# External attention with batch norm on one core: the constant's matmul widened to 128 partitions, and the second pass's transfers issued in fours

## The chip, the core and the metric

One NeuronCore of a Trainium2 chip runs the kernel. The metric is the device time of one execution in microseconds. The kernel before took 1776.95 us (median of 3 runs, 1775.78 to 1778.45).

## What is computed

The reference, cut to what matters (B, H, W, C = 16, 64, 64, 512; K = 128; f32 in and out; 65536 tokens):

```python
def _gn(v, G=32, eps=1e-5):                 # group norm over the image
    g = v.reshape(B_, H_, W_, G, C_ // G)
    m, s = mean(g, axis=(1, 2, 4)), var(g, axis=(1, 2, 4))
    return ((g - m) / sqrt(s + eps)).reshape(v.shape)

def conv(x):                                # x is _gn of the input
    q = einsum('bhwc,dc->bhwd', x, Wq) + bq
    attn = einsum('bnc,kc->bnk', q.reshape(b, h * w, c), Mk)
    attn = softmax(attn, axis=1)            # over the tokens of an image
    attn = attn / (EPS_L1 + attn.sum(axis=2, keepdims=True))
    out = einsum('bnk,ck->bnc', attn, Mv) + bv
    mean, var = out.mean(axis=(0, 1)), out.var(axis=(0, 1))
    out = (out - mean) * rsqrt(var + EPS_BN) * gamma + beta
    out = out.reshape(b, h, w, c) + x
    return where(out > 0, out, 0.2 * out)

result = x + conv(_gn(x))
```

## The kernel before

The 65536 tokens are 128 tiles (NS) of 512 tokens, 8 tiles (SB) to an image. The kernel has two passes. The first reads x, gathers the statistics of both norms, computes the attention of each tile and spills it to device memory (attn_spill, 256 KiB a tile). The second, with which the change deals, starts near 845 us. It reads x and attn again, applies the folded weights, adds x twice, with the leaky step between, and stores the result.

In the second pass the 512 channels are dealt with in two ways. Channels 0 to 255 are made in channel layout: `channel_side(i, c)` transposes x on TensorE (L628) and adds three products of the split weights and the split attention (L631 to L633) in the same bank; ScalarE evicts it with scale, bias and leak (L764), and `turn_back(i, h)` transposes it back to token layout (L612). Channels 256 to 511 are made in token layout: `token_side(i, h)` makes for each of its two groups of 128 tokens three products of 256 columns (L600, L601, L602), and a fourth (L603) that adds the batch's constant: the stationary operand `neg_ones` and the moving operand `Trow` have two rows, the high and the low part of the constant. h is the half of the tile (0 or 1).

After `token_side(i, h)` VectorE adds the scaled x (`add_x`, L1026; the scaled x is made by GpSimd at L414), ScalarE applies the leak (`leaky`, L770), and VectorE adds x to both channel halves in one instruction and puts the result in the ring (`finish`, L1032). That releases `y_ready[h]`. `token_side(i + 1, h)` waits for it, as the bank is the same. VectorE's order in iteration i is: add_x(i, 0), finish(i-1, 1), finish(i, 0), split_attn(i+2) (L1019), add_x(i, 1). TensorE's order in iteration i is: token_side(i-1, 1), turn_back(i-1, 1), channel_side(i+1, 0), token_side(i, 0), turn_back(i, 0), channel_side(i+1, 1), `turn_attn(i+2)` (L588: the four transposes of an attention tile), and once an image the next image's weights, rows and constants.

All transfers are issued by the sync engine (SP) on one queue. x and y share a ring of 12 tiles (X_SLOTS) of 1 MiB. attn has 8 slots (A2_SLOTS), filled with tiles 0 to 7 before the second pass, whose x tiles 0 to 11 were loaded at the end of the first. In the loop of L313, with GROUP = 1, SP waits until tile g is finished, stores it (L319), loads x of tile g + 8 where that is 12 or more (L324), and loads attn of tile g + 8 (L329).

The constant of an image is made by `constants(b)` on TensorE (L580), copied by ScalarE (`copy_constants`, L751) and split by VectorE (`split_constants`, L1014). Before the second pass's loop ScalarE makes `neg_ones` from two rows of ones (L772).

Of the kernel before, what the change touches and what calls it, by code (L numbers as in the profile page):

```python
# [5 lines left out]
P = 128  # L6
F32 = mybir.dt.float32
F32R = mybir.dt.float32r
ALU = mybir.AluOpType
ACT = mybir.ActivationFunctionType  # L10
# [20 lines left out]
X_SLOTS = 12  # L31
A2_SLOTS = 8
X2_AHEAD = 8
GROUP = 1

CM = 2

# [1 line left out]
def gated_attention_kernel(nc, x, Wq, bq, Mk, Mv, bv, gamma, beta, out):  # L39
# [9 lines left out]
    CC = CM * P  # L49
# [7 lines left out]
    with ExitStack() as ctx:  # L57
        def sb(name, shape, dt=F32):
            return ctx.enter_context(nc.sbuf_tensor(name, shape, dt))

        def sem(name):
            return ctx.enter_context(nc.semaphore(name))
# [9 lines left out]
        ident = sb("ident", [P, P])  # L72
        ones = sb("ones", [P, P])
# [62 lines left out]
        r_bc = sb("r_bc", [P, 2, CC])  # L136
        Tpair = sb("Tpair", [P, 2, CM])
        Trow_hi = sb("Trow_hi", [2, CC], F32R)
        Trow = sb("Trow", [2, 2, CC], F32R)
        neg_ones = sb("neg_ones", [2, P], F32R)  # L140

        xs = stage[:, :, :].rearrange("p s (j c) -> p s j c", j=4)
        zs = stage[:, 0, :].rearrange("p (s c n) -> p s c n", s=2, c=CM)
# [19 lines left out]
        aux_b = ps[:, 6, :]  # L163
# [78 lines left out]
        r_bc_ready = sem("r_bc_ready")  # L242
        Trow_hi_ready = sem("Trow_hi_ready")
        Trow_ready = sem("Trow_ready")
        neg_ones_ready = sem("neg_ones_ready")
        xr_ready = sem("xr_ready")
        q_filled = sem("q_filled")
        z_ready = sem("z_ready")
# [4 lines left out]
        y_ready = [sem(f"y_ready{h}") for h in range(2)]  # L253

        def tile_at(s, lag):

            return s - lag if 0 <= s - lag < NS else None

        def batch_at(s, r):

            n = s - SB + 1 - r
            return n // SB if n >= 0 and n % SB == 0 and n // SB < B else None
# [16 lines left out]
        @block.sync  # L279
        def _(sp):  # L280
            sp.dma_start(stage[:, 0, :], x_st[0]).then_inc(x_loaded[0], 16)
            sp.dma_start(MkS, Mk).then_inc(mk_loaded, 16)
            for n, v in enumerate((bq, bv, gamma, beta)):
                sp.dma_start(vecs[CH * n:CH * n + CH, :], v.rearrange("(c p) -> c p", p=P)).then_inc(vecs_loaded, 16)
            sp.dma_start(MvS0, Mv.rearrange("(c p) k -> p c k", p=P)).then_inc(mv_loaded, 16)
            for i in range(1, STAGE):
                if i == 2:
                    sp.dma_start(WqS, Wq.rearrange("(d p) c -> p d c", p=P)).then_inc(wq_loaded, 16)
                sp.dma_start(stage[:, i, :], x_st[i]).then_inc(x_loaded[i], 16)

            for s in range(STEPS):
                n = tile_at(s, LAG_NORM)
                if n is not None:
                    sp.wait_ge(attn_ready, n + 1)
                    sp.dma_start(attn_dram[n], attn[:, n % ATTN_SLOTS, :]).then_inc(attn_spilled[n % ATTN_SLOTS], 16)
                n = s + STAGE
                if n < NS:
                    sp.wait_ge(xt_ready, 2 * (n - STAGE + 1))
                    sp.dma_start(stage[:, n % STAGE, :], x_st[n]).then_inc(x_loaded[n % STAGE], 16)
                n = tile_at(s, LAG_LOGITS)  # L300
                if n is not None and n >= NS - X_SLOTS:
                    sp.wait_ge(logits_ready, n + 1)
                    i = n % X_SLOTS
                    sp.dma_start(ring[:, i, :], x_st[i]).then_inc(x2_loaded[i], 16)

            for q, sem_q in enumerate(attn_spilled):
                sp.wait_ge(sem_q, 16 * ((NS - q + ATTN_SLOTS - 1) // ATTN_SLOTS))
            sp.wait_ge(turned, NS)
            sp.dma_start(MvC[:, :, :], Mv.rearrange("(c p) k -> p c k", p=P)).then_inc(mv2_loaded, 16)
            for i in range(A2_SLOTS):  # L310
                sp.dma_start(attn2[:, i, :], attn_dram[i]).then_inc(attn2_loaded[i], 16)

            for g in range(0, NS, GROUP):  # L313

                for i in range(g, g + GROUP):
                    q = i % X_SLOTS
                    for h in range(2):
                        sp.wait_ge(y_ready[h], i + 1)
                    sp.dma_start(y_st[i], ring[:, q, :]).then_inc(y_stored[q], 16)  # L319
                for n in range(g + X2_AHEAD, g + X2_AHEAD + GROUP):  # L320
                    if X_SLOTS <= n < NS:
                        q = n % X_SLOTS
                        sp.wait_ge(y_stored[q], 16 * (n // X_SLOTS))
                        sp.dma_start(ring[:, q, :], x_st[n]).then_inc(x2_loaded[q], 16)  # L324
                for n in range(g + A2_SLOTS, g + A2_SLOTS + GROUP):
                    if n < NS:
                        q = n % A2_SLOTS
                        sp.wait_ge(attnT_ready, n - A2_SLOTS + 1)
                        sp.dma_start(attn2[:, q, :], attn_dram[n]).then_inc(attn2_loaded[q], 16)  # L329
            for q in range(X_SLOTS):  # L330
                sp.wait_ge(y_stored[q], 16 * ((NS - q + X_SLOTS - 1) // X_SLOTS))
# [341 lines left out]
        def _(act):  # L673
            for s in range(STEPS):
                n = tile_at(s, LAG_EXP)
                if n is not None:
                    b, g, q = n // SB, n % SB, n % SOFT
# [19 lines left out]
                b = batch_at(s, 2)  # L697
                if b is not None:
# [5 lines left out]
                    for c in range(XSPLIT):  # L704
                        ins = act.activation(A_hl[:, b % 2, 0, c, :], AT[:, CH - XSPLIT + c, :], ACT.Identity,
                                             scale=rstd[:, b, CH - XSPLIT + c:CH - XSPLIT + c + 1])
# [3 lines left out]
                if n is not None and n % SB == 0:  # L710
                    b = n // SB
# [37 lines left out]
            def copy_constants(b):  # L749
                act.wait_ge(T_psum, b + 1)  # L750
                act.activation(Trow_hi[:, :], aux_b[0:2, 0:CC], ACT.Copy).then_inc(Trow_hi_ready, 1)  # L751

            def copy_attnT(i):
                act.wait_ge(attnT_ready, i + 1)
                if i >= 3:
                    act.wait_ge(tok_filled[1], i - 2)
                act.activation(attnT_hi[:, i % 3, :], turn2_b, ACT.Copy).then_inc(attnT_hi_ready, 1)

            def evict(i, c):
                b = i // SB  # L760
                act.wait_ge(q_filled, CM * i + c + 1)
                if c == 0 and i >= 2:
                    act.wait_ge(turned_back, 2 * i - 2)
                act.activation(zs[:, i % 2, c, :], q_b[:, c, :], ACT.Prelu, bias=Tcol[:, b, c:c + 1],  # L764
                               scale=rstd[:, b, c:c + 1], alpha=LEAK).then_inc(z_ready, 1)
# [3 lines left out]
                act.wait_ge(tok_summed[h], i + 1)  # L769
                act.activation(bank, bank, ACT.Prelu, alpha=LEAK).then_inc(tok_leaky[h], 1)  # L770

            act.activation(neg_ones[:, :], ones[0:2, :], ACT.Identity, scale=-1.0).then_inc(neg_ones_ready, 1)  # L772
            act.wait_ge(Wt_psum, 1)
            act.activation(Wt_hi[:, :], q_b[:, 0, 0:CC], ACT.Copy).then_inc(Wt_hi_ready, 1)
            copy_weights(0)
# [1 line left out]
            copy_rows(0)  # L777
            copy_attnT(1)
            copy_constants(0)
            evict(0, 0)  # L780
            evict(0, 1)
            evict(1, 0)
            for i in range(NS):
                b = i // SB
# [17 lines left out]
        def _(dve):  # L802
# [52 lines left out]
            for s in range(STEPS):  # L855
# [6 lines left out]
                if n is not None and n % SB == 0:  # L862
                    b = n // SB
# [25 lines left out]
                b = batch_at(s, 1)  # L889
                if b is not None:  # L890
                    group_spread(b)
                b = batch_at(s, 2)
# [3 lines left out]
                if n is not None and n % SB == 0:  # L896
                    b = n // SB
# [14 lines left out]
                if n is not None:  # L912
                    b, g = n // SB, n % SB
# [3 lines left out]
                b = batch_at(s, 0)  # L917
# [7 lines left out]
                b = batch_at(s, 1)  # L925
# [3 lines left out]
                b = batch_at(s, 3)  # L929
# [62 lines left out]
            def split_token_weights():  # L992
                dve.wait_ge(Wt_hi_ready, 1)
                dve.tensor_tensor(Wt_lo[:, :], q_b[:, 0, 0:CC], Wt_hi[:, :], ALU.subtract).then_inc(Wt_lo_ready, 1)

            def scale_weights(b):
                if b >= 1:
                    dve.wait_ge(Wc_psum, b)
                dve.tensor_tensor(MvS[:, :, :], MvC[:, 0:CM, :], coef[:, b, 0:CM].unsqueeze(2).to_broadcast([P, CM, K]),
                                  ALU.mult).then_inc(MvS_ready, 1)  # L1000

            def split_weights(b):
                dve.wait_ge(Wc_hi_ready, b + 1)
                dve.tensor_tensor(Wc_lo[:, b % 2, :], aux_b[:, 0:CC], Wc_hi[:, b % 2, :], ALU.subtract).then_inc(Wc_lo_ready, 1)

            def pair_constants(b):
                if b >= 1:
                    dve.wait_ge(T_psum, b)
                dve.tensor_copy(Tpair[:, :, :], Tcol[:, b, CM:CH].unsqueeze(1).to_broadcast([P, 2, CM])).then_inc(Tpair_ready, 1)

            def split_constants(b):

                dve.wait_ge(Trow_hi_ready, b + 1)
                dve.scalar_tensor_tensor(out=Trow[:, b % 2, :], in0=Trow_hi[:, :], scalar=ident[0:2, 1:2], in1=aux_b[0:2, 0:CC],  # L1014
                                         op0=ALU.mult, op1=ALU.subtract).then_inc(Trow_ready, 1)

            def split_attn(i):
# [16 lines left out]
            token_weights()  # L1034
            scale_weights(0)
            pair_constants(0)
            split_token_weights()
            split_weights(0)
            split_attn(0)
# [2 lines left out]
            for i in range(NS):  # L1042
                b = i // SB
# [39 lines left out]
```

## Time and profile before

| | |
|---|---|
| median of 3 runs | 1776.95 us |
| the profiled execution | 1777.11 us, of it the span 1775.4 us |
| mean granted clock of TensorE | 0.984 |
| busy: PE, DVE, ACT, POOL | 98%, 70%, 53%, 51% of the span |
| DMA | 473.42 MB, mean 267 GB/s |
| first pass / second pass | to about 845 us / from there to the end |
| chain that ended last | PE 94%, DVE 2% |

The profile names the engines PE (TensorE matmuls), PEld (its weight loads, which may overlap the matmuls), DVE (VectorE), ACT (ScalarE), POOL (GpSimd) and SP (sync). A matmul is pipelined: its duration includes a tail that the next one overlaps. What a matmul costs PE is therefore read from the distance between starts, or from the chain, not from its duration. SPq is the sync engine's issue of a transfer. A DMA share of 1 means that all 16 engines were busy.

### The profile page before, as it was taken

To read this page: it belongs to the slowest core of one execution; us is meant where nothing else is said; L and a number is where in the kernel's file an instruction comes from. 1 tells how busy PE (TensorE), PEld (TensorE's weight loads), DVE (VectorE), ACT (ScalarE), POOL (GpSimd) and SP (SyncE) were. 2 spreads that over 40 slices of the span, in tenths; PEclk is the share of its full clock that TensorE was granted. 3 is DMA by queue.
4 is the path that set the end of the run, shared out by engine and by line. 5 is a ranking of instruction groups with operands and counts; after the bars stand their busy time and mean duration, and the time that the engine had idled before them with its cause. 6 is when DMAs were issued, how large, how long until landed. Compare 5 with 4: busy or idle time off the path is not lost.

```text
span 1775.4 us, 27910 instructions
## 1 busy us (share of the span) xinstructions
PE 1734.8 (98%) x10008; PEld 1326.2 (75%) x10008; DVE 1246.8 (70%) x2320; ACT 943.1 (53%) x1579; POOL 901.4 (51%) x705
## 2 busy tenths in 40 slices
PE   6999999999999999996999999999999999999998
PEld 6677777777777777655777778777877777777776
DVE  6688888888888888856566666666666666666665
ACT  5666666666666666642444444444444444444443
POOL 0367777777777777795333333333333333333332
PEclk9999999999999999995899999999999999999999
DMA  9556666656665665573289999999999999999984
GB/s 348 208 206 222 214 214 217 221 215 210 217 221 212 217 225 211 185 271 138 89 308 328 326 339 328 330 329 326 338 330 328 329 330 334 328 328 329 333 316 166
DMA packets 94056, 473.42 MB, mean 267 GB/s; under 512 B 10320, under 2 KB 11360, under 8 KB 44768
## 3 DMA queue, kind: packets, MB, share of 16 engines
q1 hardware_dynamic: 93920, 471.65, 74.2%
q8 instruction: 81, 1.33, 0.3%
q14 instruction: 55, 0.45, 0.1%
HBM read 303.83 MB, written 167.77 MB: 266 GB/s over the span
## 4 chain that ended last, share of the span: by engine, by line
PE 94%; DVE 2%; POOL 1%; issue 1%; DMA 1%; ACT 1%; SPq 0%; POOLq 0%; DVEq 0%; ACTq 0%
PE ps L495 18%; PE ps L464 12%; PE ps L603 9%; PE ps L612 8%; PE ps L600 7%; PE ps L628 6%; PE ps L502 5%; PE ps L601 3%; PE ps L633 3%; PE ps L602 3%; PE ps L632 3%; PE ps L631 3%; PE ps L588 3%; PE ps L527 3%; PE ps L520 3%
## 5 line engine op out<-in xcount | busy, mean ns | idle before, releaser
L414 POOL TENSOR_TENSOR stage<-ring,r_bc 128x1024 f32<-128x1024 f32 x128 | 303.5, 2371 | 601.5 <-DVE ps L1026 595.7
L1026 DVE TENSOR_TENSOR ps<-ps,stage 128x512 f32<-128x512 f32 x256 | 178.9, 699 | 347.9 <-PE ps L603 230.9
L770 ACT ACTIVATE ps<-ps 128x512 f32<-128x512 f32 x256 | 149.0, 582 | 404.8 <-DVE ps L1026 404.8
L908 DVE BATCH_NORM_STATS2 bnst<-ring 128x6 f32<-128x512 f32 x512 | 316.0, 680 | 56.4 <-ACT ring L694 56.4
L495 PE MATMUL ps<-ring,ATs 128*128 128x512 f32 x768 | 354.0, 597 | 0.6 <-ACT soft L681 0.5
L1032 DVE TENSOR_TENSOR ring<-ps,ring 128x1024 f32<-128x1024 f32 x256 | 300.4, 1215 | 3.7 <-ACT ps L770 3.7
L694 ACT ACTIVATE ring<-ps 128x1024 f32<-128x1024 f32 x256 | 248.2, 1021 | 54.5 <-PE ps L464 53.6
L464 PE MATMUL ps<-ident,stage 128*128 128x128 f32 x2048 | 246.6, 274 | 10.6 <-DMA stage<-in_x_dram 9.3
L764 ACT ACTIVATE stage<-ps,Tcol,rstd 128x512 f32<-128x512 f32 x256 | 199.4, 779 | 92.5 <-PE ps L633 92.5
L464 PEld LDWEIGHTS ps<-ident,stage 128*128 128x128 f32 x2048 | 228.4, 141 | 12.7 <-issue 5.8
L495 PEld LDWEIGHTS ps<-ring,ATs 128*128 128x128 f32 x768 | 136.0, 190 | 124.0 <-issue 122.4
L364 POOL TENSOR_TENSOR attn_acc<-attn_acc,attn 128x512 f32<-128x512 f32 x128 | 163.7, 1279 | 100.4 <-DVE attn L886 100.4
L681 ACT ACTIVATE soft<-ps,nmax 128x512 f32<-128x512 f32 x128 | 88.1, 688 | 223.8 <-DVE nmax L915 223.8
L603 PE MATMUL ps<-Trow,neg_ones 2*128 2x256 f32 x512 | 194.9, 381 | 0.0
L370 POOL TENSOR_TENSOR attn_hl<-attn,attn_hl 128x512 fp32r<-128x512 f32 x124 | 159.3, 1285 | 68.4 <-ACT attn_hl L728 68.1
L600 PE MATMUL ps<-Wt_hi,attnT_hi 128*128 128x256 f32 x512 | 186.0, 363 | 1.7 <-DVE ring L1032 1.7
L388 POOL TENSOR_TENSOR x_hl<-ring,x_hl 128x512 fp32r<-128x512 f32 x128 | 165.4, 1292 | 27.3 <-ACT x_hl L735 27.1
L612 PE MATMUL ps<-ident,stage 128*128 128x128 f32 x1024 | 168.3, 287 | 0.0
L502 PE MATMUL ps<-x_hl,A_hl 128*128 128x512 f32 x384 | 158.8, 521 | 0.4 <-POOL x_hl L388 0.4
L628 PE MATMUL ps<-ident,ring 128*128 128x128 f32 x1024 | 154.2, 273 | 0.0
L603 PEld LDWEIGHTS ps<-Trow,neg_ones 2*128 2x128 f32 x512 | 92.7, 181 | 69.4 <-issue 0.2
L601 PE MATMUL ps<-Wt_lo,attnT_hi 128*128 128x256 f32 x512 | 143.8, 281 | 0.0
(145 smaller groups left out, 2733.6 us busy)
## 6 DMA issues: line engine op xcount, KB each, us to landing
stage<-in_x_dram SPq DMA_DIRECT2D x128, 1024.0 KB, 5.1
ring<-in_x_dram SPq DMA_DIRECT2D x128, 1024.0 KB, 7.0
out_dram<-ring SPq DMA_DIRECT2D x128, 1024.0 KB, 4.9
attn_spill<-attn SPq DMA_DIRECT2D x128, 256.0 KB, 2.2
attn<-attn_spill SPq DMA_DIRECT2D x128, 256.0 KB, 7.2
ring<-in_L_conv_Wq_dram SPq DMA_DIRECT2D x1, 1024.0 KB, 8.3
ring<-in_L_conv_Mk_dram SPq DMA_DIRECT2D x1, 256.0 KB, 5.3
ring<-in_L_conv_Mv_dram SPq DMA_DIRECT2D x1, 256.0 KB, 4.2
```

What stands on the lines that cost most here:

```text
L414: pool.tensor_tensor(xr[:, i % 2, :, :], xt, r_bc[:, b % 2, :].unsqueeze(1).to_broadcast([P, 4, CC]), ALU.mult).then_inc(xr_ready, 1)
L464: mm = pe.transpose(xtb[:, c, t * P:(t + 1) * P], xs[:, s % STAGE, t, c * P:(c + 1) * P], ident[:, :])
L495: pe.matmul(bank, ATs[:, par, c, :], ring[:, n % X_SLOTS, c * ST:(c + 1) * ST], start=(c == 0), stop=False, skip_group_check=True)
L502: mm = pe.matmul(bank, A_hl[:, par, w, c, :], x_hl[:, n % 3, v, c, :], start=False, stop=(c == XSPLIT - 1 and w == 1), skip_group_check=True)
L600: pe.matmul(bank, attnT_hi[:, i % 3, tok], Wt_hi[:, :], start=(t == 0), stop=False, skip_group_check=True)
L603: mm = pe.matmul(bank, neg_ones[:, :], Trow[:, b % 2, :], start=False, stop=(t == 1), skip_group_check=True)
L612: mm = pe.transpose(half_b[:, h, 0, t, c * P:(c + 1) * P], zs[:, i % 2, c, (2 * h + t) * P:(2 * h + t + 1) * P], ident[:, :])
L628: pe.matmul(q_b[:, c, t * P:(t + 1) * P], xt, ident[:, :], is_transpose=True, start=(t == 0), stop=False, skip_group_check=True)
L694: act.activation(ring[:, s % X_SLOTS, 2 * h * ST:2 * (h + 1) * ST].rearrange("p (c n) -> p c n", c=2), xtb[:, 2 * h:2 * h + 2, :], ACT.Cop ...
L764: act.activation(zs[:, i % 2, c, :], q_b[:, c, :], ACT.Prelu, bias=Tcol[:, b, c:c + 1], scale=rstd[:, b, c:c + 1], alpha=LEAK).then_inc(z_ ...
L908: ins = dve.bn_stats(bnst[:, s // SB % 2, c, s % SB, :], ring[:, s % X_SLOTS, c * ST:(c + 1) * ST])
L1032: dve.tensor_tensor(xh, half_b[:, h, :, :, :].rearrange("p f t c -> p t f c"), xh, ALU.add).then_inc(y_ready[h], 1)
```

## The change

GROUP becomes 4. SP waits once for four finished tiles (both halves), issues their four stores, then four loads of x, then four loads of attn. `Trow` and `neg_ones` have 128 partitions. Rows 2 to 127 of both are zero: ScalarE writes zeros over Trow once, and makes neg_ones from a column `row_mask` that is 1 on the first two partitions and 0 elsewhere (the sum of the identity's first two columns, made by VectorE). VectorE writes the constant of each image into rows 0 and 1; ahead of the first it waits for the zeroing. The matmul of L603 is unchanged as code and contracts over 128 partitions instead of 2.

```diff
--- before.py
+++ after.py
@@ -31,7 +31,7 @@
 X_SLOTS = 12
 A2_SLOTS = 8
 X2_AHEAD = 8
-GROUP = 1
+GROUP = 4
 
 CM = 2
 
@@ -136,8 +136,10 @@
         r_bc = sb("r_bc", [P, 2, CC])
         Tpair = sb("Tpair", [P, 2, CM])
         Trow_hi = sb("Trow_hi", [2, CC], F32R)
-        Trow = sb("Trow", [2, 2, CC], F32R)
-        neg_ones = sb("neg_ones", [2, P], F32R)
+
+        Trow = sb("Trow", [P, 2, CC], F32R)
+        neg_ones = sb("neg_ones", [P, P], F32R)
+        row_mask = sb("row_mask", [P, 1])
 
         xs = stage[:, :, :].rearrange("p s (j c) -> p s j c", j=4)
         zs = stage[:, 0, :].rearrange("p (s c n) -> p s c n", s=2, c=CM)
@@ -242,7 +244,9 @@
         r_bc_ready = sem("r_bc_ready")
         Trow_hi_ready = sem("Trow_hi_ready")
         Trow_ready = sem("Trow_ready")
+        row_mask_ready = sem("row_mask_ready")
         neg_ones_ready = sem("neg_ones_ready")
+        Trow_zeroed = sem("Trow_zeroed")
         xr_ready = sem("xr_ready")
         q_filled = sem("q_filled")
         z_ready = sem("z_ready")
@@ -312,10 +316,10 @@
 
             for g in range(0, NS, GROUP):
 
+                for h in range(2):
+                    sp.wait_ge(y_ready[h], g + GROUP)
                 for i in range(g, g + GROUP):
                     q = i % X_SLOTS
-                    for h in range(2):
-                        sp.wait_ge(y_ready[h], i + 1)
                     sp.dma_start(y_st[i], ring[:, q, :]).then_inc(y_stored[q], 16)
                 for n in range(g + X2_AHEAD, g + X2_AHEAD + GROUP):
                     if X_SLOTS <= n < NS:
@@ -769,7 +773,6 @@
                 act.wait_ge(tok_summed[h], i + 1)
                 act.activation(bank, bank, ACT.Prelu, alpha=LEAK).then_inc(tok_leaky[h], 1)
 
-            act.activation(neg_ones[:, :], ones[0:2, :], ACT.Identity, scale=-1.0).then_inc(neg_ones_ready, 1)
             act.wait_ge(Wt_psum, 1)
             act.activation(Wt_hi[:, :], q_b[:, 0, 0:CC], ACT.Copy).then_inc(Wt_hi_ready, 1)
             copy_weights(0)
@@ -777,6 +780,10 @@
             copy_rows(0)
             copy_attnT(1)
             copy_constants(0)
+            act.wait_ge(row_mask_ready, 1)
+            act.activation(Trow[:, :, :].rearrange("p b c -> p (b c)"), row_mask[:, :].to_broadcast([P, 2 * CC]), ACT.Identity,
+                           scale=0.0).then_inc(Trow_zeroed, 1)
+            act.activation(neg_ones[:, :], row_mask[:, :].to_broadcast([P, P]), ACT.Identity, scale=-1.0).then_inc(neg_ones_ready, 1)
             evict(0, 0)
             evict(0, 1)
             evict(1, 0)
@@ -1011,7 +1018,9 @@
             def split_constants(b):
 
                 dve.wait_ge(Trow_hi_ready, b + 1)
-                dve.scalar_tensor_tensor(out=Trow[:, b % 2, :], in0=Trow_hi[:, :], scalar=ident[0:2, 1:2], in1=aux_b[0:2, 0:CC],
+                if b == 0:
+                    dve.wait_ge(Trow_zeroed, 1)
+                dve.scalar_tensor_tensor(out=Trow[0:2, b % 2, :], in0=Trow_hi[:, :], scalar=ident[0:2, 1:2], in1=aux_b[0:2, 0:CC],
                                          op0=ALU.mult, op1=ALU.subtract).then_inc(Trow_ready, 1)
 
             def split_attn(i):
@@ -1034,6 +1043,7 @@
             token_weights()
             scale_weights(0)
             pair_constants(0)
+            dve.tensor_tensor(row_mask[:, :], ident[:, 0:1], ident[:, 1:2], ALU.add).then_inc(row_mask_ready, 1)
             split_token_weights()
             split_weights(0)
             split_attn(0)
```

## Rows read from the trace of the kernel before

**Rows 1.** The page, busy time and share of each engine.

```profile
PE 1734.8 (98%) x10008; PEld 1326.2 (75%) x10008; DVE 1246.8 (70%) x2320; ACT 943.1 (53%) x1579; POOL 901.4 (51%) x705
```

**Rows 2.** Windows: length, busy of each engine (instructions), PE clock, DMA share, GB/s.

```profile
1300.00:1400.00 100.00, 100.00 (x602) 79.70 (x601) 62.11 (x77) 46.32 (x76) 34.69 (x19) 1.00 0.92 333
```

**Rows 3.** Waits, 900 to 1776 us: who waited for whom, us, times, longest.

```profile
PE ps L600 <- DVE ring L1032: 1.7, 2, 1.4
```

**Rows 4.** Order of time on SP: start, duration, instruction; tiles 0 and 120 on.

```profile
865.69 0.34 SPq L319 DMA_DIRECT2D out_dram<-ring  x1
...
1725.22 45.91 SPq L319 DMA_DIRECT2D out_dram<-ring  x8
```

**Rows 5.** Chain that ended last: start, its share of the path, line.

```profile
1303.37 0.12 PE ps L601
...
1303.61 0.31 PE ps L603
1303.91 0.32 PE ps L600
...
1304.78 0.59 PE ps L612 x4
1305.37 0.44 PE ps L628 x4
```

**Rows 6.** Order of time, TensorE and its weight loads, one token group.

```profile
1300.17 0.19 PEld L601 LDWEIGHTS ps<-Wt_lo,attnT_hi 128*128 128x128 f32 x1
1300.29 0.28 PE L601 MATMUL ps<-Wt_lo,attnT_hi 128*128 128x256 f32 x1
...
1300.62 0.18 PEld L603 LDWEIGHTS ps<-Trow,neg_ones 2*128 2x128 f32 x1
1300.62 0.38 PE L603 MATMUL ps<-Trow,neg_ones 2*128 2x256 f32 x1
```

**Rows 7.** Order of time, from the constant's matmul to the store's issue.

```profile
1301.11 0.70 DVE L1026 TENSOR_TENSOR ps<-ps,stage 128x512 f32<-128x512 f32 x1 [2.62 <-PE ps L603]
...
1301.72 2.35 DVE L1032 TENSOR_TENSOR ring<-ps,ring 128x1024 f32<-128x1024 f32 x2
...
1302.56 0.60 PE L588 MATMUL ps<-ident,attn 128*128 128x128 f32 x4
...
1303.01 0.34 SPq L319 DMA_DIRECT2D out_dram<-ring  x1
```

**Rows 8.** Order of time, start of the second pass.

```profile
850.31 0.37 ACT L751 ACTIVATE Trow_hi<-ps 2x256 fp32r<-2x256 f32 x1 [0.34 <-PE ps L580]
...
852.40 0.41 PE L600 MATMUL ps<-Wt_hi,attnT_hi 128*128 128x256 f32 x1
852.61 0.41 PE L601 MATMUL ps<-Wt_lo,attnT_hi 128*128 128x256 f32 x1
```

**Rows 9.** DMA issues, 862 to 890 us: count, KB each, median us to landing.

```profile
out_dram<-ring SPq DMA_DIRECT2D x4, 1024.0 KB, 4.5
attn<-attn_spill SPq DMA_DIRECT2D x4, 256.0 KB, 4.7
```

**Rows 10.** The same, 1300 to 1330 us.

```profile
attn<-attn_spill SPq DMA_DIRECT2D x4, 256.0 KB, 7.1
```

**Rows 11.** Windows: one store alone; loads alone; attn reload; one mixed cycle.

```profile
1771.50:1774.00 2.50, 0.00 (x0) 0.00 (x0) 0.00 (x0) 0.00 (x0) 0.00 (x0) 0.50 1.01 419
3.00:26.00 23.00, 14.52 (x106) 13.30 (x107) 13.33 (x23) 9.81 (x10) 0.00 (x0) 1.00 1.02 412
...
829.00:836.50 7.50, 6.67 (x24) 4.48 (x25) 1.79 (x7) 0.00 (x0) 0.00 (x0) 0.50 0.93 309
1303.75:1310.50 6.75, 6.75 (x42) 5.42 (x41) 4.06 (x6) 2.93 (x6) 3.07 (x3) 1.00 0.96 351
```

**Rows 12.** Windows: fall of the clock, and its low stretch.

```profile
802.00:803.00 1.00, 0.27 (x3) 0.03 (x1) 0.89 (x2) 1.00 (x3) 0.84 (x1) 0.57 0.38 148
...
844.70:853.00 8.30, 7.92 (x28) 5.53 (x28) 3.13 (x8) 3.08 (x7) 4.33 (x4) 0.50 0.00 0
```

## What the change is predicted to do

> **What bounds the kernel now.** I read the page's busy times and slices first, then the waits of the second pass, then the chain, then the order of time of one tile. The page gives PE 98% of the span [rows 1]. In 100 us of the second pass PE is busy throughout at a granted clock of 1.00, while the DMA engines are at 0.92 and move 333 GB/s [rows 2]. So two resources are near their end, and PE is the one that sets the time: the waits of 900 to 1776 us have PE idle for 1.7 us in all [rows 3]. Of the profiled execution, 1775.4 us of span plus 1.7 us around it are 1777.1 us, against a median of 1776.95 us: one stands for the other.
>
> The pace: the store of tile 0 is issued at 865.69 us and that of tile 120 at 1725.22 us [rows 4]. That is 859.5 / 120 = 7.16 us a tile (7.03 us between neighbours, and a little each batch). Each tile moves 1 MiB in, 1 MiB out and 256 KiB of attn, 2.36 MB.
>
> **Part 1: the constant on all partitions.** The chain shows where PE's time goes [rows 5]. The second and third product of a token tile (L601, L602) take 0.12 us each. The constant's (L603), with 2 partitions and the same 256 columns, takes 0.31 us, and the one after it pays as well: L600 0.32 us where 0.12 us is its price after a 128-partition product, and the four transposes of L612 0.59 us where L628's four take 0.44 us. The records of PE and of its weight loads show why [rows 6]: the load of L601 begins 0.12 us ahead of its matmul, under the one before. The load of L603 begins at 1300.62, together with its matmul, so it hides under nothing. The same is seen at the change back. I take it that a weight load is hidden only when the rows in use stay the same. With 128 partitions on both sides that holds, and per L603 0.19 us go, 0.20 us where L600 follows and 0.15 us where L612 follows. Four L603 a tile, two of each kind: 4 x 0.19 + 2 x 0.20 + 2 x 0.15 = 1.46 us.
>
> Not all of it comes through. In the order of time [rows 7] DVE's add begins at 1301.11, after the constants of half 0, its finish of the other half runs at 1301.72 for 1.2 us, and the store's issue follows at 1303.01, once it is done; PE's last transposes before it can use that bank (L588, from 1302.56, 0.4 us) end just then. In those 2 us PE has just enough other work. The 0.15 us of that L612 therefore becomes a wait for DVE's finish (which is late next), and 1.31 us a tile remain: 7.16 - 1.31 = 5.85 us. The bounds are 0 (below) and 1.46 us.
>
> The Trainium skill speaks against this gain. Its page "TensorE: Matmul & The Clock Gate" (Part 2, LDWEIGHTS, and the table "Why this matters for your kernels") holds that the row count doesn't matter to a weight load and that a K=32 matmul takes as long as one with K=128. By that rule padding from 2 rows gains nothing. The single durations agree with it, the spacing in the chain doesn't.
>
> The setup adds one small DVE add, two ACT activations and a wait of DVE for the zeroed rows. ACT ends its copy of the constants near 850.7 (0.37 us from 850.31), and the zeroing of 128x512 should take about the 0.58 us of L770, the other some 0.3 us. They end near 851.6, DVE's small split after them near 852, and PE wants it all at 852.40 [rows 8]. PE's channel side hides them; cost 0, and up to 1 us if that cover is gone. Behind DVE's wait stands add_x of tile 0, which waits for PE anyway; behind ACT's stands evict(0,0), which waits for PE's channel side. Later batches have no such wait.
>
> **Part 2: the transfers in fours.** Nothing is removed: 128 stores, 116 loads of x, 120 of attn. What moves is when the sync queue issues them. Now tile n+8 of attn is issued when tile n is finished. After the change, at the moment T when tile g+3 is finished, the queue issues four stores, then x of g+8 to g+11, then attn of g+8 to g+11. I read in the order of time how far ahead PE is at such a moment: the store of tile j follows at 1303.01 on the transpose of attn j+3, which began at 1302.56 [rows 7]. With j = g+3, attn g+6 is done at T, g+7 is there, and PE wants g+8 at T + 2 x 5.85 - 0.45 = T + 11.3 us. Before the change it had five tiles of time for that transfer; now it has two.
>
> When does attn g+8 land? Transfers of one queue land in their order. In the first tiles of the pass, where only a store and an attn load are issued together, the small load takes 4.7 us although the store ahead of it takes 4.5 us [rows 9]; with a load of x between them attn takes 7.1 us [rows 10]. So attn g+8 comes behind 4 stores and 4 loads, 8.39 MB. A store alone runs at 419 GB/s, loads alone at 412 GB/s, and the attn reload at 309 GB/s, 0.85 us a tile [rows 11]. The pair of store and attn has landed 0.4 + 4.7 = 5.1 us after the first issue; 2.5 + 0.85 us of it are data and some 0.4 us one change of direction, so 1.3 us are start and receipt. One mixed cycle moves its 2.36 MB in 6.75 us (351 GB/s, [rows 11]), against 5.0 + 0.85 us at the rates alone: changes of direction cost 0.9 us. The sum is D = 1.3 + 8.39/0.419 (20.0) + 0.85 + 0.9 = 23.0 us. PE wants it at T + 11.3: it stands still for 11.7 us in every group. Landing of x g+8 (T + 15) is late too, but less. The bounds: without the cost of changes 22.1 us, and at the rate of store and attn mixed (that pair is 1.31 MB in 5.1 - 1.3 = 3.8 us, 345 GB/s) 1.3 + 8.65/0.345 + 0.9 = 27.3 us. I take 23.0, as the blocks are long and of one direction.
>
> From the landing to the next T: the transposes of attn g+8 to those of g+10 are two tiles, 11.7 us, and 0.45 us more to the issue. The queue is then empty for some 10 us (attn g+11 lands at T + 25.5), since it has issued all it may.
>
> The clock: PE's granted clock went from 1.00 to 0.50 (1.2 GHz) at 802 us, when PE had become busy for only 0.27 of 1 us; after idle time it stayed at 0.50 from 844.7 to 853 us, although PE was busy for 7.92 of 8.3 us [rows 12]. So a stop of 11.7 us brings the lower level. At it L601 follows L600 by 0.21 us, where after a 128-partition product 0.12 us is usual ([rows 8] against [rows 5]). The lost share is 1 - 0.12/0.21 = 0.43, at most 0.43 x 8.3 = 3.6 us a group and at least 0 (no fall). That stretch had small idle gaps, and a group restarts with none, so I take two thirds of it, 2.4 us.
>
> **The sum.** A group of four takes 23.0 + 0.45 + 11.7 + 2.4 = 37.55 us, 9.4 us a tile, where it took 28.6.
> - T of the first group: tile 3 was at 865.7 + 3 x 7.16 = 887.2 [rows 4]; less 4 x 1.31, 882.0 us.
> - Second group: no x is loaded yet, so attn 8 lands after 1.3 + 10.0 + 0.85 + 0.9 = 13.0 us: 882.0 + 13.0 + 0.45 + 11.7 = 907.2 us.
> - 29 groups more (to tile 123): 29 x 37.55 = 1089.0, 1996.2 us.
> - The last group wants nothing new: 4 x 5.85 = 23.4, 2019.6 us.
> - Four stores at the end instead of one: 1.3 + 10.0 + 0.8 for the rest, 12.1: span 2031.7, with the 1.7 us around it 2033 us.
>
> **The rivals.**
> 1. Padding gains nothing (the skill's rule), the groups wait all the same. 7.16 us a tile: group 23.0 + 0.45 + 14.3 + 2.4 = 40.2 us; 915.8 + 29 x 40.2 + 28.6 + 12.1 + 1.7 = 2124 us. For it: equal durations of the matmuls (0.38 us for L600 and L603). Against: the loads' starts. 0.08.
> 2. Long blocks run no faster than mixed traffic (D = 27.3 us): group 41.85 us. The parts of the sum that are not the 29 groups are 907.2 + 23.4 + 12.1 = 942.7, so 942.7 + 29 x 41.85 + 1.7 = 2158 us. For it: no row shows a store longer than 1 MiB. 0.08.
> 3. The other side, faster: the loads don't stand behind the stores, since reads and writes may run in parallel, and attn g+8 lands within 11.3 us of T, x g+8 within 13. From that point PE never stops, and the transfers alone set the pace: 20.0 + 4 x 0.85 + 1.3 of changes = 24.7 us a group (PE needs 23.4). 882.0 + 31 x 24.7 + 12.1 + 1.7 = 1661 us. For it: the DMA share of 0.92 now falls with fewer changes. Against: the attn load that took 4.7 us behind a single store. 0.10.
> 4. Neither: no gain from padding and no wait, so the change doesn't do what it says: 887.2 + 31 x 28.6 + 12.1 + 1.7 = 1788 us. 0.02.
>
> **How the numbers follow.** The main case has 0.70, with its own bounds from 942.7 + 29 x 34.25 + 1.7 = 1938 us (no loss by the clock, D 22.1) to 2068 us (3.6 us lost). The rivals have 0.28; 0.02 is left for no change. A measurement of this kernel tells about 0.2% from no change. Faster by more: 0.11; within: 0.02; slower: 0.87. The range 1940 to 2170 us takes in most of the main case, rivals 1 and 2, and leaves out 3 and 4 and some of the edges, together 2 in 10.
>
> **What would show it.** PE in the second pass near 60 to 65% busy, idle ahead of L588 (transposes of attn), some 30 times about 12 us, released by the DMA of attn. The sync queue's issues in bunches about 37.5 us apart; attn landing 22 us and more after T. L603 at spacings of 0.12 us with its load ahead of it. Granted clock falling and rising in each group. DMA rates of 410 to 420 GB/s in blocks with gaps of 10 us between. If PE stands ahead of L628 instead, x and not attn is last; if PE never stops, rival 3 holds; if L603 keeps 0.31 us, rival 1.

## The result and the profile after

The changed kernel takes 2046.85 us (median of 4 runs, 2044.44 to 2048.09) against 1777.7 us: a ratio of 1.1514, 95% interval 1.1494 to 1.1534. It is 15% slower, and 14 us from the predicted 2033 us. The profiled execution has a span of 2044.0 us.

The page of the changed kernel, its busy times, slices (DMA is their share, PEclk the granted clock in tenths), and the chain:

```profile
PE 1627.7 (80%) x10008; PEld 1320.2 (65%) x10008; DVE 1232.9 (60%) x2321; ACT 945.4 (46%) x1580; POOL 903.0 (44%) x705
...
PE   7999999999999998795775766766766766766765
...
PEclk9999999999999998697887887887887887887888
DMA  8566666665666656157476576576576576575574
...
PE 57%; DMA 23%; SPq 12%; DVE 3%; issue 3%; POOL 1%; ACT 0%; DVEq 0%; POOLq 0%; ACTq 0%
```

The chain of the kernel before:

```profile
PE 94%; DVE 2%; POOL 1%; issue 1%; DMA 1%; ACT 1%; SPq 0%; POOLq 0%; DVEq 0%; ACTq 0%
```

PE was busy for 1734.8 us [rows 1] and is now for 1627.7 us in a span that is 269 us longer. The first 16 slices, which hold the first pass, look as they did; in the second pass PE, the DMA engines and the clock all have gaps in a repeating pattern. DMA was on 1% of the chain's time and is now on 23%, and the issue of transfers (SPq) went from 0% to 12%.

The waits of the changed kernel, 900 to 2044 us (who waited for whom, total us, times, longest):

```profile
PEld ps L592 <- DMA attn<-attn_spill: 368.8, 29, 13.8
...
PE ps L592 <- DMA attn<-attn_spill: 356.1, 29, 13.3
```

L592 is the transpose of attn. TensorE stops ahead of it 29 times, 12.3 us each, where it had no wait for a transfer before [rows 3]. One group shows the mechanism in order of time. First the sync queue, then the chain of the same group (start, its part of the chain, line):

```profile
1400.37 3.07 SPq L323 DMA_DIRECT2D out_dram<-ring  x4
...
1439.64 3.04 SPq L323 DMA_DIRECT2D out_dram<-ring  x4
```

```profile
1408.67 16.03 DMA attn<-attn_spill
...
1424.75 1.12 PE ps L592 x4
1425.86 0.21 PE ps L604
1426.08 0.21 PE ps L605
...
1430.77 0.12 PE ps L605
1430.89 0.12 PE ps L606
1431.02 0.12 PE ps L607
1431.13 0.12 PE ps L604
...
1431.60 0.44 PE ps L616 x4
```

The stores are issued at T = 1400.37 us, TensorE takes up attn g+8 at 1424.75, 24.4 us later, and the next T follows 14.9 us after that. Over all 29 groups the means are 24.0 and 14.1 us. Four stores, four loads of x and four of attn lie in one queue, in that order: what is wanted first stands last. The same rows show part 1 at work: L607, the constant's matmul, was at 0.31 us [rows 5] and takes 0.12 us, as do L604 and the others after it, and four transposes of L616 take 0.44 us, not 0.59 us.

The clock and the transfers in that group (windows: length, busy of each engine, PE clock, DMA share, GB/s):

```profile
1401.20:1411.00 9.80, 9.68 (x75) 8.81 (x74) 6.28 (x10) 4.85 (x9) 4.43 (x2) 1.00 1.04 410
1410.00:1424.00 14.00, 2.14 (x16) 1.66 (x15) 2.96 (x3) 1.81 (x3) 1.34 (x1) 0.75 1.01 390
1425.00:1430.00 5.00, 5.00 (x23) 4.81 (x23) 1.39 (x2) 1.18 (x2) 1.52 (x1) 0.50 0.02 6
1432.00:1439.00 7.00, 6.87 (x50) 6.01 (x49) 5.12 (x7) 3.73 (x6) 2.38 (x1) 1.00 0.00 0
```

A group has three parts. For some 11 us after T both work, TensorE and the transfers (410 GB/s). Then TensorE has used up its data and stands, while the transfers run on. Then TensorE works and next to nothing is transferred, as the queue has issued all that it may. Only the first part is as before; in the other two one of them idles. After the stop TensorE works at 1.2 GHz (0.50) for some 6 us.

The transfers of this group alone, 1400 to 1439 us in 40 slices of 0.98 us (the busy share in tenths, then GB/s):

```profile
DMA  0999999999998999999999999400000000000000
GB/s 0 395 412 403 403 403 403 412 445 429 336 218 269 412 395 445 437 420 420 412 437 437 372 403 393 164 21 0 0 0 0 0 0 0 0 0 0 0 0 0
```

The rate dips once, some 10 to 12 us after T, where the stores give way to the loads.

The setup came out nearly as predicted. The order of time in the changed kernel:

```profile
850.75 0.61 ACT L784 ACTIVATE Trow<-row_mask 128x512 fp32r<-128x512 f32 x1
...
851.27 0.29 ACT L786 ACTIVATE neg_ones<-row_mask 128x128 fp32r<-128x128 f32 x1
...
852.09 0.36 PE L604 MATMUL ps<-Wt_hi,attnT_hi 128*128 128x256 f32 x1 [0.37 <-DVE Trow L1023]
```

TensorE waited 0.37 us for the first Trow. Its clock rose near 850.4 us in this execution and near 853.3 us in that of before, so that it arrived earlier and less was covered; that this is the reason is argued and was not tried.

### The profile page after: what moved, and what is told of

It is laid out like the page before. It is cut to its first block, busy times and chain, and to the rows that moved or that the text cites. A ratio compares the mean times of both kernels' runs of the same rounds, so it can differ in the third digit from the quotient of the medians.

```text
span 2044.0 us, 27817 instructions
## 1 busy us (share of the span) xinstructions
PE 1627.7 (80%) x10008; PEld 1320.2 (65%) x10008; DVE 1232.9 (60%) x2321; ACT 945.4 (46%) x1580; POOL 903.0 (44%) x705
## 4 chain that ended last, share of the span: by engine, by line
PE 57%; DMA 23%; SPq 12%; DVE 3%; issue 3%; POOL 1%; ACT 0%; DVEq 0%; POOLq 0%; ACTq 0%
DMA attn<-attn_spill 23%; PE ps L499 16%; PE ps L468 10%; SPq L328 7%; SPq L323 4%; PE ps L506 4%; PE ps L632 3%; PE ps L531 3%; PE ps L616 3%; PE ps L524 2%; PE ps L592 2%; PE ps L604 2%; DVE ring L1041 2%; PE ps L607 2%; PE ps L605 2%
## 5 line engine op out<-in xcount | busy, mean ns | idle before, releaser
L592 PE MATMUL ps<-ident,attn 128*128 128x128 f32 x512 | 92.6, 311 | 357.6 <-DMA attn<-attn_spill 357.4
L592 PEld LDWEIGHTS ps<-ident,attn 128*128 128x128 f32 x512 | 70.6, 159 | 384.1 <-DMA attn<-attn_spill 370.5
L1028 DVE TENSOR_TENSOR attnT_lo<-ps,attnT_hi 128x512 fp32r<-128x512 f32 x128 | 87.5, 684 | 368.6 <-ACT attnT_hi L761 368.6
L468 PE MATMUL ps<-ident,stage 128*128 128x128 f32 x2048 | 246.8, 274 | 10.6 <-DMA stage<-in_x_dram 9.3
L761 ACT ACTIVATE attnT_hi<-ps 128x512 fp32r<-128x512 f32 x128 | 75.6, 591 | 368.3 <-PE ps L592 368.3
L604 PE MATMUL ps<-Wt_hi,attnT_hi 128*128 128x256 f32 x512 | 167.8, 328 | 2.3 <-DVE ring L1041 2.0
L632 PE MATMUL ps<-ident,ring 128*128 128x128 f32 x1024 | 161.1, 281 | 8.6 <-issue 0.3
L616 PE MATMUL ps<-ident,stage 128*128 128x128 f32 x1024 | 162.6, 283 | 0.0
```

The source lines that it names most:

```text
L468: mm = pe.transpose(xtb[:, c, t * P:(t + 1) * P], xs[:, s % STAGE, t, c * P:(c + 1) * P], ident[:, :])
L592: mm = pe.transpose(turn2_b[:, t * P:(t + 1) * P], attn2[:, i % A2_SLOTS, t * K:(t + 1) * K], ident[:, :])
L604: pe.matmul(bank, attnT_hi[:, i % 3, tok], Wt_hi[:, :], start=(t == 0), stop=False, skip_group_check=True)
L616: mm = pe.transpose(half_b[:, h, 0, t, c * P:(c + 1) * P], zs[:, i % 2, c, (2 * h + t) * P:(2 * h + t + 1) * P], ident[:, :])
L632: pe.matmul(q_b[:, c, t * P:(t + 1) * P], xt, ident[:, :], is_transpose=True, start=(t == 0), stop=False, skip_group_check=True)
```

## The experiments

Theory: the two parts pull in opposite directions. Part 1 takes over 1 us a tile off TensorE, part 2 puts what TensorE wants behind 8 MiB of other transfers, and the place in the queue with the depth of the buffers is the whole of its cost. Rivals: part 1 is worth nothing; long blocks in one direction are slow in themselves; the fall of the clock makes the loss (a rival that the prediction did not list).

### Each part alone

**pad_only**, the changed kernel with

```diff
-GROUP = 4
+GROUP = 1
```

> Part 1 alone: the constant on 128 partitions, transfers one tile at a time as before. My theory: PE needs 5.85 us a tile, but the transfers of a tile take 5.85 us of data and 0.9 us of changes of direction, 6.75 us, and become the bound. 865 + 12 x 5.85 + 115 x 6.75 + 6 = about 1718 us (1625 us if the transfers were no bound). The chain shows L607 at 0.12 us and no stop ahead of the transposes of attn longer than 3 us. Rival (padding gains nothing): 1777 us.

Measured: 1633.95 us, ratio 0.92 (0.9184 to 0.9215). The padding is worth 143 us. My 1718 us was wrong, its other branch (no bound by the transfers) was near. Windows of this kernel, and its waits from 950 to 1600 us:

```profile
1300.00:1400.00 100.00, 98.46 (x716) 87.36 (x715) 71.24 (x91) 54.81 (x90) 41.43 (x21) 1.00 1.01 391
```

```profile
PEld ps L632 <- issue: 27.3, 81, 0.3
PEld ps L604 <- DVE ring L1041: 14.7, 69, 0.2
```

The transfers move 391 GB/s with the same mix and order that gave 333 GB/s before [rows 2], and TensorE waits for none of them. So the 6.75 us that I had taken as the time that a tile's transfers need did not bind, and a DMA share of 0.92 had left room for 17% more. The kernel before shows two losses in each tile, a stretch in which the queue has run empty and a slow one where the store gives way to the load (its store was issued at 1303.01 us):

```profile
1303.50:1303.75 0.25, 0.25 (x2) 0.18 (x1) 0.25 (x1) 0.25 (x2) 0.00 (x0) 1.00 0.03 8
...
1306.00:1306.50 0.50, 0.50 (x5) 0.41 (x4) 0.00 (x0) 0.13 (x1) 0.50 (x1) 1.00 1.01 229
```

In the mean of 105 tiles the slow stretch falls to 219 GB/s and costs some 0.8 us at 420 GB/s (an estimate from the packets of the trace). So the 0.9 us a cycle were a true reading of that kernel. What was wrong was to carry them over to a kernel whose queue doesn't run empty: in pad_only the same stretch falls only to 306 GB/s and costs some 0.3 us. Why it is shallower there, no run shows. A tile takes 6.02 us between neighbours and 6.05 us in the mean (7.03 and 7.16 before).

**fours_only**, the kernel before with part 2 alone:

```diff
-GROUP = 1
+GROUP = 4
...
+                for h in range(2):
+                    sp.wait_ge(y_ready[h], g + GROUP)
                 for i in range(g, g + GROUP):
                     q = i % X_SLOTS
-                    for h in range(2):
-                        sp.wait_ge(y_ready[h], i + 1)
```

> Part 2 alone: transfers in fours, the constant on 2 partitions as before. My theory: PE stops in every group for attn g+8. With 7.16 us a tile: 24.4 us to the landing (as the changed kernel shows) + 0.45 + 14.3 + 2.4 for the clock = 41.5 us a group, 915.8 + 29 x 41.5 + 42.4 = 2162 us; with the 23.0 us of the prediction 2124 us. Rival (the padding brought nothing in the changed kernel either): 2047 us. Rival (the fours cost nothing by themselves): 1777 us.

Measured: 2185.74 us, ratio 1.2321 (1.2287 to 1.2356). Its waits, 900 to 2174 us:

```profile
PE ps L588 <- DMA attn<-attn_spill: 289.7, 29, 10.8
```

Groups are 42.1 us apart (916.41 to 2136.63 us in 29 groups; 41.5 expected), and the time is 24 us above the 2162 us expected. The start at attn g+8 came 24.05 us after T in the mean, so the 24.4 us of one group was too long, and the stretch behind it took 18.0 us where I had 17.1. With fours the padding is worth 139 us (2186 to 2047), in ones 143 us: the parts add up. Part 2 alone costs 409 us; the change's net loss of 269 us is what part 1 left of it.

### Is it the place in the queue?

**attn_first**, the changed kernel with the loop over attn moved ahead of that over the stores:

```diff
                 for h in range(2):
                     sp.wait_ge(y_ready[h], g + GROUP)
+                for n in range(g + A2_SLOTS, g + A2_SLOTS + GROUP):
+                    ...
+                        sp.dma_start(attn2[:, q, :], attn_dram[n]).then_inc(attn2_loaded[q], 16)
                 for i in range(g, g + GROUP):
```

> The changed kernel, but the four loads of attn are issued ahead of the four stores, then x. My theory (place in the queue decides): attn g+8 lands 2 to 3 us after T and costs no stop; x g+8 is next, behind 3.4 us of attn and 4 stores: it lands at T + 18 and is wanted at T + 13. A group takes 18.1 + 10.1 = 28.2 us without and 30.6 us with a fall of the clock: 1760 to 1830 us, and PE waits ahead of L632. Rival (the fours slow every transfer, wherever attn stands): near 2047 us.

Measured: 1850.36 us. Its waits, 950 to 1600 us, name the next in line, x, as expected, ahead of L632:

```profile
PE ps L632 <- DMA ring<-in_x_dram: 114.5, 21, 6.5
```

5.5 us a stop. 197 us come back from the order of issue alone. It is 20 us beyond my upper end: a group takes 31.3 us in the mean where I had 30.6, and I have not split that.

**loads_first**, the same with x moved ahead of the stores as well (attn, x, stores).

> The changed kernel, groups of four and 8 slots as they are, but in each group attn is issued first, then x, then the stores. My theory (the fours hurt only by what stands ahead of attn and x): attn g+8 lands 3 us after T, x g+8 at T + 8, PE never stops; 4 x 6.02 = 24.1 us a group by PE, 9.44 MB / 0.410 = 23.0 us by the transfers and up to 1.5 us of bubble, as x waits for the stores of the last group: 1640 to 1690 us. Rival (the fours cost something beside the place in the queue): above 1720 us.

Measured: 1640.16 us, ratio 0.9232. The fours cost 6 us beside pad_only, about what three more stores after the last tile take. TensorE has no wait for a transfer left. No bubble showed.

**loads_first_unpadded**, that order and the fours with the constants of the kernel before.

> Transfers in fours with attn and x issued ahead of the stores, the constant on 2 partitions as in the kernel before. My theory (fours cost nothing once nothing that PE waits for stands behind the stores, but the last four stores end some 7 us later): 1784 us, PE's 7.16 us a tile as before. Rival (fours slow or speed the transfers or PE in themselves): outside 1770 to 1795 us.

Measured: 1784.29 us, ratio 1.0043 (1.0028 to 1.0058); expected 1784. Fours in this order leave the pace nearly as it was (7.13 us a tile from tile 8 to tile 120, 7.16 before).

### Depth and size

**attn12**, the changed kernel with

```diff
-A2_SLOTS = 8
+A2_SLOTS = 12
```

> The changed kernel with 12 slots for attn instead of 8, so that each group of four loads attn g+12 to g+15: the depth is changed, not the grouping. My theory: attn has six tiles of time and never stops PE; x g+8 lands at T + 14.2, wanted at T + 13.2. The transfers bind: about 24.7 to 25 us a group, 1665 to 1680 us. Rival (long blocks of one direction are slow in themselves): above 1777 us.

Measured: 1717.74 us, ratio 0.9675. Only the depth of attn differs, and 329 us of time are gone. x is next, as the waits of 950 to 1600 us say, and more than I had allowed:

```profile
POOL stage L418 <- DMA ring<-in_x_dram: 121.6, 25, 5.6
...
PE ps L632 <- DMA ring<-in_x_dram: 51.7, 24, 3.1
```

2.2 us a group instead of the one or so that I had, and GpSimd's product with x waits as well. Nor did the transfers bind, as I had expected: from 1300 to 1400 us they moved 363 GB/s at a share of 0.92. The extra stop is some 33 us in 29 groups, of the 38 us by which the time lies above my upper end; that this is the whole reason is argued.

**twos**, the changed kernel with `GROUP = 2`.

> The changed kernel with groups of two, order as it is (stores, x, attn). My theory: attn g+8 lands 13 to 14 us after T and is wanted four tiles later, at T + 23.6: no stop, PE's 6.02 us a tile holds: 1634 to 1650 us. Rival (groups of any size stop PE for attn): above 1720 us.

Measured: 1636.35 us, ratio 0.9208. Half the group size with half the data ahead and four tiles of time: TensorE has no wait for a transfer. Groups of two lose 2 us beside pad_only and groups of four 413 us, so that the loss is not in proportion to the group: it begins where the landing comes after the use. No other size was run.

### The constant's matmul: how many rows?

**rows64**, as pad_only, with 64 partitions in the matmul:

```diff
-mm = pe.matmul(bank, neg_ones[:, :], Trow[:, b % 2, :], ...
+mm = pe.matmul(bank, neg_ones[0:64, :], Trow[0:64, b % 2, :], ...
```

> As the run with part 1 alone (1634 us), but the matmul of the constant uses 64 partitions of neg_ones and Trow. My theory (a weight load is hidden only when the rows in use are the same as in the matmul before): L607 stays at 0.31 us in the chain and the time near 1777 us, as with 2 partitions. Rival (only a very small number of rows is slow): near 1634 us.

Measured: 1776.81 us, ratio 0.9995 (0.9985 to 1.0004). The chain of this kernel:

```profile
1301.34 0.12 PE ps L606
1301.46 0.31 PE ps L607
1301.77 0.31 PE ps L604
1302.08 0.12 PE ps L605
```

64 rows cost exactly what 2 did, 128 rows cost nothing extra. So it is not smallness that costs: a matmul that uses part of the rows among matmuls that use all of them pays 0.19 us, and so does the one behind it. That it is the change that costs, and not the partial matmul as such, fits both payments; no run puts two partial matmuls of the same rows behind each other.

### The clock

**kept_busy** puts 80 matmuls (`WARM`) whose result is overwritten ahead of TensorE's wait for attn g+8:

```diff
+                if i >= 8 and i % GROUP == 0:
+                    for _ in range(WARM):
+                        pe.matmul(turn2_b[:, 0:CC], Wt_hi[:, 0:P], Wt_hi[:, :], start=True, stop=True)
+                    pe.wait_ge(attn2_loaded[i % A2_SLOTS], loads(attn2_loaded, i))
```

> The changed kernel with 80 idle-time matmuls (128x256, result overwritten) on TensorE ahead of its wait for attn g+8, 80 x 0.12 = 9.6 us of a stop of 12.3 us: the stop stays, the clock should not fall. My theory (the low clock after the stop lies on the path from the landing of attn to the next T, 2.4 to 2.9 us a group): 2047 - 29 x 2.4 to 2.9 = 1963 to 1977 us, with a granted clock near 1.00. Rival (the engines behind TensorE, not its clock, set that stretch): 2040 to 2050 us.

Measured: 2061.85 us, outside both branches. It did not test what it should. One group in it, in order of time, and its windows:

```profile
1308.58 9.74 PE L595 MATMUL ps<-Wt_hi 128*128 128x256 f32 x80
1321.32 1.11 PE L598 MATMUL ps<-ident,attn 128*128 128x128 f32 x4 [3.00 <-DMA attn<-attn_spill]
```

```profile
1317.00:1318.00 1.00, 1.00 (x11) 1.00 (x10) 0.00 (x0) 0.00 (x0) 0.00 (x0) 1.00 1.04 442
1318.00:1319.00 1.00, 0.32 (x3) 0.11 (x1) 0.00 (x0) 0.00 (x0) 0.00 (x0) 1.00 0.89 367
...
1320.00:1321.00 1.00, 0.00 (x0) 0.00 (x0) 0.00 (x0) 0.00 (x0) 0.00 (x0) 0.92 1.04 389
1321.00:1322.00 1.00, 0.68 (x3) 0.68 (x4) 0.00 (x0) 0.00 (x0) 0.00 (x0) 0.50 0.46 168
```

The extra matmuls ended 3 us early and the clock fell in the rest of the stop. They also stood ahead of attn 8, where there was hardly a stop: the second T came 8.5 us later than in the changed kernel (915.60 us for 907.08), which is over half of the 15 us by which this kernel is slower. **kept_busy2** has `WARM = 104`, from attn tile 12 on.

> As the kept-busy run, which ended its extra matmuls 3 us early (the clock fell all the same) and also had them where there was hardly a stop: now 104 of them (12.5 us), only ahead of attn tiles 12, 16, 20 and so on. The waits of the changed kernel give a stop of 12.3 us a group; 38.08 - 12.3 = 25.8 us of work a group against 4 x 6.02 = 24.1 us at full clock. My theory: the fall of the clock costs 1.7 us a group, so with the clock held 2047 - 29 x 1.7 = 1998 us. Rival (the clock's fall costs nothing that counts): 2047 us or more.

Measured: 2011.16 us, and the clock held:

```profile
1300.00:1400.00 100.00, 98.56 (x748) 90.75 (x747) 51.35 (x66) 40.16 (x66) 29.34 (x14) 1.00 0.61 241
```

Groups are 36.8 us apart (982.42 to 1976.94 us in 27), against 38.1 us. The time is 36 us shorter, 1.2 us a group, where 1.7 were expected. The means over 29 groups say why. From the landing of attn g+8 to the next T it took 12.47 us instead of 14.14: the clock's fall costs 1.67 us a group, 48 us in all, as expected. But attn g+8 landed 24.38 us after T instead of 23.94, which takes 0.44 us back; no run shows the reason for that. The rest of part 2's loss, some 365 us of 413, is the stop. TensorE now looks 99% busy in a kernel that stands still for a third of the time.

### What held part 1 back

**early_attn**, pad_only with attn's transposes, copy and split one step earlier:

```diff
+                if i + 2 < NS:
+                    turn_attn(i + 2)
                 if i + 1 < NS:
                     channel_side(i + 1, 1)
-                if i + 2 < NS:
-                    turn_attn(i + 2)
...
+                if i + 2 < NS:
+                    split_attn(i + 2)
                 finish(i, 0)
-                if i + 2 < NS:
-                    split_attn(i + 2)
```

(and on ScalarE `copy_attnT(i + 2)` ahead of `evict(i + 1, 1)`.)

> Part 1 alone (1634 us, 6.02 us a tile), and the transposes of attn one step earlier on TensorE, their copy on ScalarE and their split on VectorE too (the split ahead of the finish of half 0). My theory (the 0.3 us a tile by which part 1 fell short of 5.72 us is the split that stands behind two finishes on VectorE, while TensorE's channel side waits for it): 5.72 to 5.8 us a tile, 1634 - 120 x 0.25 = 1600 to 1610 us. Rival (the transfers, at a DMA share of 1.01 and 392 GB/s, are the bound of 6.02 us): 1634 us.

Measured: 1601.21 us, ratio 0.9011 (0.8996 to 0.9027), the fastest of all: 177 us below the kernel before. The wait of L632 in pad_only is gone from its waits. The profile names no releaser for that wait ("issue"), but the order of time of pad_only does, as the code of channel_side asks for the split first:

```profile
1309.66 0.68 DVE L1028 TENSOR_TENSOR attnT_lo<-ps,attnT_hi 128x512 fp32r<-128x512 f32 x1
...
1310.42 0.42 PEld L632 LDWEIGHTS ps<-ident,ring 128*128 128x128 f32 x4
```

L632 begins 0.07 us after the split's end, and so it does nearly each time that its load comes after a gap of more than 0.1 us (112 times in pad_only). The run moved the transposes, the copy and the split together; which of the three moves was needed was not tried. Windows:

```profile
1300.00:1400.00 100.00, 100.00 (x746) 90.61 (x745) 74.83 (x94) 56.20 (x93) 43.41 (x22) 1.00 1.01 409
```

The transfers moved 409 GB/s at the same share of 1.01 at which pad_only moved 391: a share of 1 did not mean that they bound it.

**early_attn_twos** is that with `GROUP = 2`.

> The same with transfers in groups of two. If the transfers bind and fewer changes of direction make them faster, this is faster than the run before it by more than 3 us. If they don't bind, it is 2 to 3 us slower, as the last two stores end later.

Measured: 1602.87 us. The ranges touch those of early_attn (1600.23 to 1601.92 against 1601.73 to 1605.62), so that the 1.7 us are at the edge of what can be told; groups of two bring no gain.

## Why the prediction was right, and where its terms were off

**Direction and mechanism.** The likeliest case came true by its named steps: the sync queue's order, attn g+8 last in line, TensorE's stop at its transposes 29 times, 12.3 us each (11.7 predicted), the queue empty from then on. T of the first group was 881.60 us (882.0), of the second 907.08 (907.2). Groups were then 38.08 us apart (907.08 to 2011.31 in 29), 37.55 predicted. The 0.53 us, 29 times, are 15 us. The end after the last T took 32.7 us of span instead of 35.5, and the rest of the 14 us is small. That the total came so near is in part luck: the terms below err by up to 1 us a group, in both directions.

**The terms of a group**, which erred in both directions (measured: means of the 29 groups):

| | predicted | measured |
|---|---|---|
| D, from T to the landing | 23.0 us | 23.9 us |
| two tiles of TensorE and 0.45 us | 12.15 us | 12.5 us (from kept_busy2) |
| fall of the clock | 2.4 us | 1.7 us (the changed kernel less kept_busy2) |
| sum | 37.55 us | 38.1 us |

In D the rates were right: 415 GB/s for the stores and 425 GB/s for x in the mean, and the dip between them costs some 0.85 us, where I had 0.9 us. The mis-sized term is the 1.3 us for start and receipt. In the mean the data begin 0.9 us after T, and the last x has landed at T + 23.2 us, some 1.5 us after its data should be through (0.9 + 10.1 + 0.85 + 9.9 = 21.7 us, an estimate from the rates above): 2.4 us in place of 1.3. The first attn followed 0.7 us behind the last x (0.85 predicted).

**Part 1** was forecast at 1.31 us a tile. It is 7.16 - 6.05 = 1.1 us. The removal itself was right, 0.12 us for 0.31 and all that follows. The step that failed is "which is late next": I named DVE's finish ahead of token_side, for 0.15 us. That wait is there, 0.2 us in over half of the tiles, but the larger one is VectorE's split of attn, which stands behind two finishes while TensorE's channel side needs it, 0.3 us. early_attn moved it, with the transposes and the copy, and got 33 us, some 0.27 us a tile. With it part 1 brings 7.16 - 5.79 = 1.4 us of the 1.46 us that the removal could bring at most.

**Rival 1** (padding gains nothing) falls by pad_only. The rule of the Trainium skill, "TensorE: Matmul & The Clock Gate", Part 2 (the row count doesn't matter to a weight load), is true of the duration of the load here too, 0.18 us with 2 rows and 0.19 us with 128; its hiding is another matter, and there this case's chain differs. The spacing of the records told it. The prediction was too kind to this rival when it let the durations speak for it (0.38 us for L600 and L603): that L600 stood behind an L603 and paid as well. L601, between full ones, has 0.28 us [rows 6], and the padded matmul has 0.28 us too.

**Rival 2** (long blocks are slow) falls by loads_first, which has the same blocks and no loss. **Rival 3** (reads pass the stores): its price was 1661 us; in the changed kernel attn lands behind all eight others, and all 364 transfers of the second pass landed in the order of their issue. What it supposed, loads that don't wait for the stores, comes about in loads_first, where the order of issue brings it (1640 us). **Rival 4** falls with 1 and 3.

**The clock.** I had taken two thirds of the longest low stretch of the kernel before. TensorE works at the low clock for some 6 us in the changed kernel, which by my share of 0.43 would cost 2.6 us; it costs 1.7. Part of what TensorE does there would perhaps have waited for other engines anyway; that was not tried.

## What to carry to other kernels

Before transfers are issued in groups, count for the first load of a group the tiles between its issue and its use, and the bytes that stand ahead of it in the queue: here two tiles (12 us) against 8.4 MB (21 us). That lost 413 us beside ones; with the loads ahead of the stores it was 6 us, with groups of two 2 us, and with four more slots still 84 us. When a change has two parts, run each alone: one of these was worth 8% and was buried under the other. And read what a matmul costs from the spacing of starts, for its neighbour too: one that uses fewer rows than those around it costs twice, at itself and at the next.

## What the runs showed of the hardware that I had not expected

- 64 rows are as dear as 2 between matmuls of 128 rows: 0.31 us, and 0.31 us for the next, against 0.12 us.
- One core's mixed loads and stores ran at 409 GB/s in blocks of 1 MiB and 256 KiB, in strict turn, in a kernel whose DMA share was 1.01 (333 GB/s and a share of 0.92 before). Where a store gave way to a load the rate fell to 219 GB/s before, to 306 GB/s in pad_only and to 374 GB/s in early_attn (means by quarters of a microsecond).
- At a DMA share of 1.01 the rate was 391 GB/s in one kernel and 409 GB/s in another: the share says that the engines hold work, not that they can move no more.
- In kept_busy the granted clock went from 1.00 to 0.50 in a stop of which 9.7 us were dense matmuls and only the last 3 us idle; in kept_busy2, with the stop filled, it stayed at 1.00 from 852 to 1998 us.
